# The last stage of a decoder: quantised values turned in float32 instead of bfloat16, and scaled on two engines

## The edit

Both bfloat16 tiles `xq` and `hq` go away. TensorE turns the float32 tiles `xm` and `hm`, MAGIC still in them, against the float32 identity; ScalarE's copies out of the bank become activations with a bias of -MAGIC. VectorE's `xq` and GpSimd's `hq` operations are gone. `hm` of even batches stays on ScalarE; `hm` of odd batches is made on GpSimd by a tensor_scalar (times `inv2`, plus MAGIC). The semaphore `hm` becomes two, one for each parity.

```diff
 # GpSimd; ahead of this in the same step: veps, rstd of batch t-6; behind it: xo of batch t-6
+            nc.gpsimd.memset(down[:], -MAGIC).then_inc(down_s, 1)
...
                 i, b = t - 4, t % 2
-                if live(i, NB):
-                    wait(pool, hm_s, i + 1)
+                if live(i, NB) and b:
+                    wait(pool, inv2_s, i // 2 + 1)
                     wait(pool, hT_p, i - 1)
-                    nc.gpsimd.tensor_tensor(hq[:, b], hm[:, b], K.magic[:].to_broadcast([S, FB]), ALU.subtract
-                                            ).then_inc(hq_s, 1)
+                    nc.gpsimd.tensor_scalar(hm[:, b], h[:, i % 4], inv2[:, i // 2 % 2, b:b + 1], MAGIC,
+                                            ALU.mult, ALU.add).then_inc(hm_s[1], 1)
 # VectorE
-                if live(t, NB):
-                    wait(dve, xm_s, t + 1)
-                    wait(dve, xT_p, t - 1)
-                    nc.vector.tensor_scalar(xq[:, t % 2], xm[:, t % 2], -MAGIC, None, ALU.add).then_inc(xq_s, 1)
 # ScalarE
-                    nc.scalar.copy(xqT[:, b], xT_b[:, 0:S]).then_inc(xT_s, 1)
+                    nc.scalar.activation(xqT[:, b], xT_b[:, 0:S], ACT.Identity, bias=down[:]).then_inc(xT_s, 1)
...
-                    nc.scalar.copy(hqT[:, b], hT_b[:, 0:FB]).then_inc(hT_s, 1)
+                    nc.scalar.activation(hqT[:, b], hT_b[:], ACT.Identity, bias=down[:]).then_inc(hT_s, 1)
                 i, b = t - 4, t % 2
-                if live(i, NB):
+                if live(i, NB) and not b:
                     wait(act, inv2_s, i // 2 + 1)
-                    wait(act, hq_s, i - 1)
+                    wait(act, hT_p, i - 1)
                     nc.scalar.activation(hm[:, b], h[:, i % 4], ACT.Identity, bias=K.magic[:],
-                                         scale=inv2[:, i // 2 % 2, b:b + 1]).then_inc(hm_s, 1)
+                                         scale=inv2[:, i // 2 % 2, b:b + 1]).then_inc(hm_s[0], 1)
 # TensorE
-                    wait(pe, xq_s, i + 1)
+                    wait(pe, xm_s, i + 1)
                     wait(pe, xT_s, i)
-                    nc.tensor.transpose(xT_b[:, 0:S], xq[:, b], K.identb[:]).then_inc(xT_p, 1)
+                    nc.tensor.transpose(xT_b[:, 0:S], xm[:, b], K.ident[:]).then_inc(xT_p, 1)
                 i, b = t - 5, (t - 5) % 2
-                    wait(pe, hq_s, i + 1)
+                    wait(pe, hm_s[b], i // 2 + 1)
                     wait(pe, hT_s, i)
                     for c in range(C):
-                        last = nc.tensor.transpose(hT_b[:, 128 * c:128 * c + 128], hq[:, b, 128 * c:128 * c + 128],
-                                                   K.identb[:])
+                        last = nc.tensor.transpose(hT_b[:, 128 * c:128 * c + 128], hm[:, b, 128 * c:128 * c + 128],
+                                                   K.ident[:])
```

More of the change, by code:

```diff
@@ L1631, in bit_ffn @@
         xm = sb("xm", [S, 2, D])
-        xq = sb("xq", [S, 2, D], BF16)
         xqT = sb("xqT", [D, 2, S], BF16)
@@ L1640, in bit_ffn @@
         hm = sb("hm", [S, 2, FB])
-        hq = sb("hq", [S, 2, FB], BF16)
+        down = sb("minus_magic", [128, 1])
         hqT = sb("hqT", [128, 2, FB], BF16)
@@ L1649, in bit_ffn @@
         Bk = K.bank
-        xT_b, g_b, u_b, hT_b, y_b, w_b = Bk[0][:].bitcast(BF16), Bk[1], Bk[2], Bk[3][:].bitcast(BF16), Bk[4], Bk[5]
+        xT_b, g_b, u_b, hT_b, y_b, w_b = Bk[0], Bk[1], Bk[2], Bk[3], Bk[4], Bk[5]
+        wT_b = Bk[3][:].bitcast(BF16)
         wr, wsum_s, wtot_p, wp, wT_p, wT_s = sem("wr"), sem("wsum"), sem("wtot"), sem("wp"), sem("wT_ps"), sem("wT")
         am_s, step_s, inv_s, dg_s = sem("am"), sem("step"), sem("inv"), sem("dg")
-        xm_s, xq_s, xT_p, xT_s, gu_p, g_s, h_s = (sem("xm"), sem("xq"), sem("xT_ps"), sem("xT"), sem("gu_ps"),
+        xm_s, xT_p, xT_s, gu_p, g_s, h_s = (sem("xm"), sem("xT_ps"), sem("xT"), sem("gu_ps"),
                                                   sem("gate"), sem("h"))
         am2_s, step2_s, inv2_s, dh_s = sem("am2"), sem("step2"), sem("inv2"), sem("dh")
-        hm_s, hq_s, hT_p, hT_s, y_p, r_s = sem("hm"), sem("hq"), sem("hT_ps"), sem("hT"), sem("y_ps"), sem("r")
+        hm_s, hT_p, hT_s, y_p, r_s, down_s = ((sem("hm_even"), sem("hm_odd")), sem("hT_ps"), sem("hT"), sem("y_ps"), sem("r"),
+                                               sem("minus_magic"))
         stat, agg, veps_s, rst, x_s, out_s = (sem("stat"), sem("agg"), sem("veps"), sem("rst"), sem("x_new"),
@@ L1740, in _ @@
                 dve.wait_ge(wT_p, n + 1)
-                nc.vector.tensor_copy(wT[:, n], hT_b[:, 0:FB]).then_inc(wT_s, 1)
+                nc.vector.tensor_copy(wT[:, n], wT_b[:, 0:FB]).then_inc(wT_s, 1)
             def body(t, p):
@@ L1772, in body @@
                     wait(dve, step2_s, pair + 1)
-                    wait(dve, hm_s, (pair - 1) * 2)
+                    wait(dve, hm_s[0], pair - 1)
+                    wait(dve, hm_s[1], pair - 1)
                     nc.vector.reciprocal(inv2[:, pb], step2[:, pb]).then_inc(inv2_s, 1)
-                if live(t, NB):
-                    wait(dve, xm_s, t + 1)
-                    wait(dve, xT_p, t - 1)
-                    nc.vector.tensor_scalar(xq[:, t % 2], xm[:, t % 2], -MAGIC, None, ALU.add).then_inc(xq_s, 1)
                 if chain:
@@ L1788, in body @@
                     wait(dve, dg_s, i2 // G + 1)
-                    wait(dve, hm_s, i2 - 3)
+                    wait(dve, hm_s[i2 % 2], i2 // 2 - 1)
                     nc.vector.scalar_tensor_tensor(out=h[:, i2 % 4], in0=u_b[:],
@@ L1798, in _ @@
         def _(act):
+            act.wait_ge(down_s, 1)
             def body(t, p):
@@ L1801, in body @@
                     wait(act, inv_s, t // G + 1)
-                    wait(act, xq_s, t - 1)
+                    wait(act, xT_p, t - 1)
                     nc.scalar.activation(xm[:, t % 2], K.X[:, t, :], ACT.Identity, bias=K.magic[:],
@@ L1837, in _ @@
                 for c in range(C):
-                    last = nc.tensor.transpose(hT_b[:, 128 * c:128 * c + 128], wqb[:, n, 128 * c:128 * c + 128],
+                    last = nc.tensor.transpose(wT_b[:, 128 * c:128 * c + 128], wqb[:, n, 128 * c:128 * c + 128],
                                                K.identb[:])
```

## The computation

```python
def _act_quant(x):
    scale = 127.0 / jnp.clip(jnp.max(jnp.abs(x), axis=-1, keepdims=True), 1e-05)
    xq = jnp.clip(jnp.round(x * scale), -128.0, 127.0) / scale
    return x + jax.lax.stop_gradient(xq - x)

def _bitlinear(x, w):
    return jnp.einsum('bsi,oi->bso', _act_quant(x), _weight_quant(w))
gate = jax.nn.silu(_bitlinear(x, w_gate))      # (32, 128, 512)
up = _bitlinear(x, w_up)                       # (32, 128, 512)
return _bitlinear(gate * up, w_down)           # (32, 128, 128)
...
x = _layernorm(x + _L1_ffn_ref(x, L1_ffn_w_gate, L1_ffn_w_up, L1_ffn_w_down), axis=-1)
```

## Where the time went without the edit

| what | value |
|---|---|
| time, median of three runs (lowest to highest) | 1757.49 us (1756.15 to 1758.22) |
| profiled execution: its own time, and its span | 1755.3 us, 1753.5 us |
| busy over the span: PE, DVE, ACT, POOL | 87%, 77%, 68%, 62% |
| last stage: first work of it (`wsum`), first `hq`, end | 1630.95, 1648.46, 1753.5 us |
| `hq` of one batch to `hq` of the next, steady (1698.42 to 1701.54) | 3.12 us |
| granted TensorE clock, 1640 to 1753 us | 0.50 |
| busy in 1700 to 1720 us: PE, DVE, ACT, POOL | 13.69, 15.71, 16.28, 16.26 us |
| GpSimd `veps` start to `rstd` end in one batch (1700.21 to 1701.04) | 0.83 us |
| PE: start of gate product to start of up product, to start of `xT` (1698.09, 1698.52, 1698.94) | 0.43, 0.42 us |
| PE: start of `y` to start of the next gate product (1700.80 to 1701.20) | 0.40 us |
| PE in an earlier stage: four float32 transposes 128x128, start to the next product's start (774.21 to 774.95; clock 0.73 over 770 to 775) | 0.74 us |
| ACT: `xm` 128x128 (scale and bias), `xqT` copy 128x128, exponential 128x128 with a bias from the bank | 0.48, 0.26, 0.39 us |

### One profiled run, no edit

The page is one execution under the profiler, slowest core; times in us unless marked ns, Lnnn a source line. Parts: engine busy times, 40 slices in busy tenths (PEclk is TensorE's granted clock), DMA queues, the critical chain, the costliest instruction groups (busy, mean ns, idle before and its releaser), DMA issues. The chain is left out here.

```text
span 1753.5 us, 36393 instructions
## 1 busy us (share of the span) xinstructions
PE 1531.2 (87%) x12020; PEld 1161.2 (66%) x12020; DVE 1346.2 (77%) x3289; ACT 1199.1 (68%) x3064; POOL 1081.3 (62%) x1410
## 2 busy tenths in 40 slices
PE   5999997599999778648999999999999999998565
PEld 3666665477777567636777777777777777776232
DVE  4777773768787658758888888888888988875685
ACT  4778784355555467448878778877877877875585
POOL 2444544156777647577767767767777776750387
PEclk9999999799999979969999999999999999999655
DMA  8200000053243100000000000000000000000000
GB/s 195 65 2 2 2 2 2 1 106 97 91 103 94 43 1 1 1 1 1 1 2 1 1 2 1 1 2 2 1 1 2 1 2 1 2 2 1 6 22 23
DMA packets 39496, 38.94 MB, mean 22 GB/s; under 512 B 7016, under 2 KB 27472, under 8 KB 39184
## 3 DMA queue, kind: packets, MB, share of 16 engines
q1 hardware_dynamic: 39312, 36.63, 8.0%
HBM read 34.38 MB, written 2.23 MB: 21 GB/s over the span
## 5 line engine op out<-in xcount | busy, mean ns | idle before, releaser
L1457 ACT ACTIVATE e_prob<-psum,e_neg_max 128x256 f32<-128x256 f32 x512 | 235.9, 473 | 161.6 <-DVE e_neg_max L1345 161.6
L1285 POOL TENSOR_TENSOR e_rs<-e_ssm,minus_half 128x8 f32<-128x8 f32 x192 | 330.6, 1722 | 16.0
L1499 PE MATMUL psum<-e_w_part,e_nT_part 128*128 128x512 f32 x960 | 292.4, 425 | 9.4 <-ACT e_v L1487 2.6
L812 POOL TENSOR_TENSOR c_hid_part<-wg,c_hid_part 128x512 fp32r<-128x512 f32 x112 | 166.2, 1502 | 91.8 <-ACT c_hid_part L871 91.8
L1345 DVE TENSOR_REDUCE e_neg_max<-psum 128x2 f32<-128x512 f32 x256 | 163.7, 681 | 74.5 <-PE psum L1543 72.2
L1283 POOL TENSOR_SCALAR e_ssm<-e_ss 128x8 f32<-128x8 f32 x192 | 73.8, 384 | 193.7 <-DVE e_ss L1365 193.7
L1499 PEld LDWEIGHTS psum<-e_w_part,e_nT_part 128*128 128x128 f32 x960 | 164.7, 193 | 40.4 <-ACT e_v L1487 12.4
L1560 PE MATMUL psum<-ident,e_prob 128*128 128x128 f32 x1024 | 161.8, 281 | 7.7 <-DVE e_probT L1351 7.7
L367 ACT ACTIVATE a_prob<-psum,a_neg_max 128x128 f32<-128x128 f32 x512 | 139.9, 393 | 19.1 <-DVE a_neg_max L303 19.1
L1359 DVE TENSOR_SCALAR e_prob<-e_prob,e_rden 128x256 f32<-128x256 f32 x512 | 146.1, 349 | 4.5
L1543 PE MATMUL psum<-e_kT,e_qT 64*128 64x256 f32 x1024 | 146.1, 404 | 0.0
(11 more groups left out here) (265 smaller groups left out, 3747.3 us busy)
## 6 DMA issues: line engine op xcount, KB each, us to landing
c_wide<-comb_rows SPq DMA_DIRECT2D x32, 256.0 KB, 3.4
c_wide<-comb_rows SPq DMA_DIRECT2D x16, 224.0 KB, 3.0
c_wide<-comb_rows SPq DMA_DIRECT2D x16, 192.0 KB, 3.1
c_wide<-comb_rows SPq DMA_DIRECT2D x16, 160.0 KB, 3.0
ctx_tok<-in_ctx SPq DMA_DIRECT2D x4, 512.0 KB, 6.9
c_wide<-comb_rows SPq DMA_DIRECT2D x16, 128.0 KB, 3.2
out_dram<-f_xo SPq DMA_DIRECT2D x32, 64.0 KB, 1.6
x_tok<-in_x SPq DMA_DIRECT2D x4, 448.0 KB, 6.9
```

The lines of the kernel that those rows point to most:

```text
L812: nc.gpsimd.tensor_tensor(hidp[1][:, n % PARTS], hid[:, n % RING], hidp[0][:, n % PARTS].bitcast(F32), ALU.subtract).then_inc(hl_s, 1)
L1285: nc.gpsimd.tensor_tensor(rs[:, c], ssm[:, c], K.half[:, 0:8], ALU.pow).then_inc(rs_s, 1)
L1457: last = nc.scalar.activation(prob[:, b4, h], score[odd][:, 256 * n:256 * n + 256], ACT.Exp, bias=neg_max[:, b4, h:h + 1], accum_out=den[: ...
L1499: last = nc.tensor.matmul(dst, nTp[m][:, i % 4, src], w_p[n][:, c0:c0 + 512], start=(k == 0), stop=(k == 2))
```

## Measured

New time over old: 1.0019, so close to no change.

The changed kernel takes 1760.11 us (median of 13 runs, 1759.07 to 1761.68) against 1756.39 us for the kernel before (13 runs, 1755.21 to 1759.13): a ratio of 1.0019, 95% interval 1.0011 to 1.0028. It is 3.7 us slower. The profiled execution took 1760.8 us, its span is 1759.0 us.

A forecast was written before the change was run, and what follows sets the result against it. The prediction took a GpSimd ring over two steps to bound the last stage: 6.8 us, 3.4 a batch, 0.28 over 3.12, times 32 about 9 us more. Likeliest 1766 us, between 1747 and 1774.

The forecast's parts named there:

- The old ring: Last stage before the change: hq 1.04 us, transposes 0.64, copy to hm 0.48, hm 0.81 set 3.12 us a batch; change cuts it.
- TensorE's ring: Last stage, TensorE's own order with its wait for the hqT copy: estimated at 3.22 us a batch at clock 0.50.
- the way from the first transpose to the copy: Term of TensorE's order in the last stage: float32 transposes, nearly twice their bfloat16 time, put at 0.99 us.
- The 0.13 us for the bias: Term in ScalarE's hqT copy: a bias adds about 0.13 us, the copy's term being 0.77 us.
- The ring through GpSimd: Last stage, two steps from y through statistics, rstd, odd hm, transposes and copy to y: 6.8 us, 3.4 a batch.
- that scaling of 512 columns: GpSimd's tensor_scalar for odd hm: 3.5 ns a column from 8- and 128-column rows, carried to 2.1 us.
- Times 32: Last stage: 0.28 us a batch over 3.12, times 32, about 9 us more; the stage's ends about cancel.
- The branch that came true: Last stage: if the clock stays and GpSimd's tensor_scalar is short, TensorE's order gives about 1760 us.
- its three outcomes: Whole kernel: faster by over 0.2% chance 0.27, within 0.2% 0.21, slower by over 0.2% 0.52.
- The clock stays: TensorE in the last stage: the main estimate kept the granted clock at 0.50, with float32 transposes nearly twice bfloat16 time.
- the rise of the clock: Last stage: longer transposes bring 2.4 GHz; with tensor_scalar at 1.5 us both rings fall under 2.8 us a batch, about 1747 us.

## Looking back

### Why the prediction was right in direction and wrong in size

**The main cause.** The kernel became 3.7 us slower (1760.11 against 1756.39 us) because the float32 transposes lie in a ring that the change made the slowest: TensorE issues the gate product, the up product, the transpose of the input (`xT`) and the four transposes of the 512 inner values, waits for ScalarE's copy of them, and only then issues the last product (`y`). At the granted clock of 0.50 (1.2 GHz) this ring takes 3.31 us a batch, where the old pace was 3.12. With the transposes alone put back to bfloat16 (and the rounding left out) the period fell to 2.77 us and the stage from 126.6 to 110.4 us: the transposes cost 16.2 us, and the rest of the change is worth 12.1, from 122.6 to 110.4. The bias in the copies lies in the same ring: without it (which leaves out the subtraction of the constant) the period was 3.21 us and the stage 3.2 us shorter.

**The old ring goes: right.** The prediction said that before the change a ring of GpSimd's subtraction of the constant (1.04 us), transposes, copy and scaling set 3.12 us, and that the change takes it apart. In the kernel before with two unused products added, which brought the clock to full, the same ring still set 2.91 us; the changed kernel with the same products ran at 2.52.

**TensorE's ring: right in kind, 0.09 us too short.** It was put at 3.22 us and is 3.31. The term that was mis-sized is the way from the first transpose to the copy, 0.99 us predicted and 1.09 measured: four float32 transposes are issued in 0.86 us at half clock, four bfloat16 ones in 0.42 (1650.28 to 1650.70, in the kernel before with the added products, ahead of the clock's rise). The 0.13 us for the bias was 0.10 to 0.11: with plain copies the period is 3.21 us, and the copy of 128x512 takes 0.59 in place of 0.69. A sum of what changed comes out: before, TensorE's starts and its wait add up to about 2.65 us a batch (0.40 + 0.43 + 0.42 + 0.11 + 0.64 + 0.64 = 2.64), and 0.11 for `xT`, 0.45 for the transposes and 0.11 for the copy make 3.31.

The Trainium skill's page "TensorE: Matmul & The Clock Gate", section "Wait — 56ns, not 53.3ns?", gives the start-to-start time of a product as N over 1.2 GHz at half clock, 107 ns for 128 columns. The trace agrees for bfloat16 (0.11 us from `xT` to the next transpose) and shows twice that, 0.22 us, for a float32 transpose, which that sentence does not cover. The Trainium skill's page "ScalarE: Activation LUTs", section "What ACT_TABLE_LOAD costs", puts a pointer operand such as the bias at about 93 ns more than an immediate one; the trace has 0.10 us between the biased activation and the plain copy.

**The ring through GpSimd: there, but far too long, and this is the step that failed.** The prediction took 3.4 us a batch from a second ring over two steps (`y`, statistics, reciprocal deviation, GpSimd's scaling of the odd batch, transposes, copy, `y`), with that scaling of 512 columns at 2.1 us, carried from two other forms of the same operation, 8 columns at 384 ns and 128 at 802 ns. It took 0.69 us. The forms differ in more than columns: the one of 128 takes two per-partition scalars, the one of 512 takes one and a constant. Which difference makes the time was not tried. At 0.69 the result is ready 1.2 us before TensorE wants it: with the pieces as measured, and 0.07 for the semaphore as predicted, this ring adds up to 2.00 + 0.93 + 0.68 + 0.07 + 1.09 + 0.75 = 5.5 us for two steps, 2.8 a batch, under TensorE's 3.31. Making all of the scaling on ScalarE left the period at 3.31 us and the stage at 126.7 against 126.6. So at the granted clock of 0.50 neither a gain nor a loss comes from the split. With the clock brought to full by two added products, the ring does show: TensorE waits for GpSimd's result in every second step, and two steps that follow it without a gap took 4.89 us.

**Times 32: wrong by the end of the stage.** The forecast multiplied the difference by 32 batches and let the ends cancel. They don't: the first last product comes 0.65 us later, 27 periods cost 5.1 us more, and the final four batches, for which TensorE has no gate, up and `xT` work left, save 1.8 us. Sum 4.0 us in the stage; the forecast was 9 us for the kernel. Of the 5 us between them, 2.9 come from the period (3.31 us in place of 3.4) and 2.1 from the ends.

**The branch that came true, partly by luck.** The prediction named it: with the clock unchanged and a short tensor_scalar, TensorE's ring gives about 1760 us. That is the mechanism that the runs show, and the time was 1760.1. The closeness is in part luck: the branch's 0.10 us a batch over 3.12 makes 3.2 us on top of 1757.5, while the measured 0.19 makes 6.1, of which the ends of the stage take 2.1 back, and the kernel before came out at 1756.4. The direction was right, but the measured ratio of 1.0019 (1.0011 to 1.0028) lies just below the 0.2% from which the prediction counts a kernel as slower: of its three outcomes, the one within 0.2% had 0.21 and the slower one 0.52, and the interval reaches over the bound.

**The clock stays: right for this kernel.** The prediction gave the rise of the clock as the strongest way to a faster kernel, and 0.50 was granted through the steady part of the changed kernel's last stage although TensorE was busier (15.32 us of 20 against 13.69). What the clock costs was shown apart: with two added products a batch it went to 1.00, the four transposes to 0.44 us, and the changed kernel to 1739.06 us, 17 us under the kernel before.

### What to carry to other kernels

When a change takes apart the ring that sets the pace, add up the next one by the starts of its operations before counting the gain: here TensorE's own order stood at 2.65 us under 3.12, and 0.67 us was added to it. An in-order engine that waits for the result of its own last operation carries every operation of its step in that ring; an independent one issued inside the wait takes itself out (with the gate product moved into the wait, the first full step took 2.87 us in place of 3.31). And a duration on GpSimd is carried only between rows of the same form: here 512 columns with one per-partition scalar took 690 ns, less than 128 columns with two (801 ns).

### What was not expected of the hardware

- The clock rose without added work. Moving the gate product into the wait, nothing else, took the granted clock from 0.50 to 1.00 within the stage and the kernel to 1741.65 us, 18.5 us under the changed kernel. Two unused products of 512 columns a batch did the same in both kernels: 1739.06 us after, and 1751.32 us in the kernel before (from 1756.4). The changed kernel and its variants with bfloat16 transposes, with plain copies and with all scaling on ScalarE stayed at 0.50. A shorter period alone did not do it: with bfloat16 transposes it was 2.77 us, and the clock stayed at 0.50. Two products added to the wait did, before any step had become shorter: in the changed kernel the first added pair starts at 1652.41 us, and the granted clock was 0.62 in 1653.0 to 1653.5 and 1.00 from 1653.5 to 1655. Ahead of the rise TensorE was busy 2.52 us of a step of 2.87 with the gate product moved, and all of 1652 to 1653 us with the added products; in the changed kernel, where it stayed at 0.50, 15.32 us of 20. No run was made between these. The rise did not always hold: with the gate product moved, the clock was granted at 0.66 between 1695 and 1700 us and at 1.00 again after.
- GpSimd's tensor_scalar over 128x512 with one per-partition scalar and a constant took 690 ns, less than the 801 ns of the one over 128x128 with two per-partition scalars, and less than the 1.04 us of the tensor_tensor over 128x512 into bfloat16 that the change removed.
- The stages ahead of the last one, which no edit touches, were over (the last one's `wsum` began) between 1630.95 and 1634.86 us in the eight profiled executions. With effects of a few us in one stage, the time of the stage in the trace told the theories apart more sharply than the time of the kernel (with plain copies the stage lost 3.2 us and the median 1.8).
